# The narrow tile's operand comes from HBM in a group-inner layout, with x in three homes

## The diff under test

xe gets its 32 columns of x from HBM: a fifth transfer of GpSimd's queue in each round reads x_turned, a second copy of x that the host lays out with the group as the innermost dimension, and the ring of xe has four buffers. xe's layout becomes [P, column, group], so TensorE reads one group's weights at a stride of 8 elements. The squares move from VectorE to ScalarE, as an activation Square. x holds three of its four parts at a time: the fourth part goes to the home of the first, once that has been used. In TensorE's loop the two branches of a round become one, the staged products are divided over three of the four places of the first turn, and waits that repeat an earlier one are dropped.

```diff
+X_HOMES = 3
-PARTS = (0, 0, 0, 4, 8, 12, 16, 21, STAGED)
+PARTS = (0, 0, 6, 12, STAGED)
-        x = sb("x", [P, OCTS * OCT, FIELDS])
-        xe = [sb(f"xe{r}", [P, OCT, X_COLS]) for r in range(2)]
+        x = sb("x", [P, X_HOMES * PART_OCTS * OCT, FIELDS])
+        xe = [sb(f"xe{r}", [P, X_COLS, OCT]) for r in range(RING)]
...
             def load_x(n):
...
+                if n >= X_HOMES:
+                    sp.wait_ge(products_made, (n - X_HOMES + 1) * PART_OCTS)
+                    sp.wait_ge(corners_made, (n - X_HOMES + 1) * PART_OCTS)
...
+                pool.dma_start(xe[r][:, 0:FIELDS, :].rearrange("p f g -> p (f g)"), x_turned[:, cols])\
+                    .then_inc(xb_loaded[r], 16)
...
             def products(o):
...
-                corners = xs.rearrange("p (g n i) -> p g i n", g=OCT, i=4)[:, :, 0:4:3, :]
-                if o >= 2:
-                    dve.wait_ge(te_done, o - 1)
-                dve.tensor_tensor(xe[r][:, :, FIELDS:X_COLS].rearrange("p g (c n) -> p g c n", c=2),
-                                  corners, corners, ALU.mult)
...
-            def copy_x(o):
+            def square_corners(o):
                 if o % PART_OCTS == 0:
                     act.wait_ge(x_loaded[o // PART_OCTS], 16)
-                if o >= 2:
-                    act.wait_ge(te_done, o - 1)
-                return act.activation(xe[o % 2][:, :, 0:FIELDS], x[:, o * OCT:(o + 1) * OCT, :], ACT.Copy)
+                if o >= RING:
+                    act.wait_ge(te_done, o - RING + 1)
+                act.activation(xe[o % RING][:, FIELDS:X_COLS, :].rearrange("p (c n) g -> p g n c", c=2),
+                               octet(o).rearrange("p g (n i) -> p g n i", i=4)[:, :, :, 0:4:3], ACT.Square)\
+                    .then_inc(corners_made, 1)
...
-                            last = pe.matmul(te_ps[side * 64:side * 64 + X_COLS, row, i * 64:(i + 1) * 64], xe[r][rows, g, :],
+                            last = pe.matmul(te_ps[side * 64:side * 64 + X_COLS, row, i * 64:(i + 1) * 64], xe[k][rows, :, g],
...
                             with pe.If(turn < 1):
-                                staged_part(2 * k)
+                                staged_part(k)
                             with pe.Else():
                                 if k == 0:
-                                    pe.reg_add(loads, loads, 16 * GROUP_B)
+                                    pe.reg_add(loads, loads, 16 * (GROUP_B + 1))
                                 first_tile(k, rounds, loads, frees, emptied)
-                            with pe.If(turn < 1):
-                                staged_part(2 * k + 1)
-                            with pe.Else():
                                 narrow_tile(k, frees)
                                 second_tile(k)
```

More of the change, by code:

```diff
@@ L46, with k80_kernel @@
 ROW_SETS = SIDE_B // ROW_B
-PARTS = (0, 0, 0, 4, 8, 12, 16, 21, STAGED)
-def k71_kernel(nc, x_dims, w0_turned, w0_rows, w1, out):
+PARTS = (0, 0, 6, 12, STAGED)
+def k80_kernel(nc, x_dims, x_turned, w0_turned, w0_rows, w1, out):
     with ExitStack() as ctx:
@@ L140, in k71_kernel @@
         products_made = sem("products_made")
+        corners_made = sem("corners_made")
         t1_done = sem("t1_done")
@@ L168, in gram_pieces, with octet @@
                 yield rows, slots, own[q, side, :, q * EIGHT * SIDE_B:].rearrange("m (g n) -> m g n", n=width)
+        def octet(o):
+            home = o % (X_HOMES * PART_OCTS) * OCT
+            return x[:, home:home + OCT, :]
         block = ctx.enter_context(nc.Block())
@@ L174, in load_x @@
             def load_x(n):
-                groups = slice(n * PART_OCTS * OCT, (n + 1) * PART_OCTS * OCT)
-                cols = slice(groups.start * FIELDS, groups.stop * FIELDS)
-                sp.dma_start(x[:, groups, :].rearrange("p g f -> p (g f)"), x_dims[:, cols]).then_inc(x_loaded[n], 16)
+                if n >= X_HOMES:
+                    sp.wait_ge(products_made, (n - X_HOMES + 1) * PART_OCTS)
+                    sp.wait_ge(corners_made, (n - X_HOMES + 1) * PART_OCTS)
+                home = n % X_HOMES * PART_OCTS * OCT
+                cols = slice(n * PART_OCTS * OCT * FIELDS, (n + 1) * PART_OCTS * OCT * FIELDS)
+                sp.dma_start(x[:, home:home + PART_OCTS * OCT, :].rearrange("p g f -> p (g f)"), x_dims[:, cols]).then_inc(x_loaded[n], 16)
             def load_w1(k):
@@ L406, in products @@
                 r = o % 2
-                xs = x[:, o * OCT:(o + 1) * OCT, :].rearrange("p g f -> p (g f)")
+                xs = octet(o).rearrange("p g f -> p (g f)")
                 if o % PART_OCTS == 0:
@@ L549, in _ @@
                 if i in (ACROSS - 1, ACROSS):
-                    copy_x(i - ACROSS + 1)
+                    square_corners(i - ACROSS + 1)
             for o in range(OCTS):
@@ L561, in _ @@
                 if o + 2 < OCTS and o + 2 not in LATER:
-                    copy_x(o + 2)
+                    square_corners(o + 2)
                 if o + 1 == CHUNK_OCTS:
                     for later in LATER:
-                        last = copy_x(later)
-                    last.then_inc(te_free, 1)
+                        square_corners(later)
+                    act.wait_ge(corners_made, LATER[-1] + 1)
+                    act.sem_inc(te_free, 1)
             load_gram(CHUNKS - 1)
@@ L607, in near_product @@
                     pe.wait_ge(w_cross_cleared, BLOCKS)
-                pe.wait_ge(w_cross_made, CROSS_OPS[k // 2])
+                if k % 2 == 0:
+                    pe.wait_ge(w_cross_made, CROSS_OPS[k // 2])
                 pe.wait_ge(w1_loaded[k], 16)
@@ L613, in extra_product @@
             def extra_product(e):
-                pe.wait_ge(w_extra_made, 2)
+                if e == 0:
+                    pe.wait_ge(w_extra_made, 2)
                 bank = staged_bank(EXTRA_AT + e)
@@ L621, in far_product @@
             def far_product(k):
-                pe.wait_ge(w_cross_flip_made, 1)
+                if k == 0:
+                    pe.wait_ge(w_cross_flip_made, 1)
                 q, upper = divmod(k, 2)
@@ L627, in across_product @@
             def across_product(n):
-                pe.wait_ge(w_half_made, 2 * HALVES)
+                if n == 0:
+                    pe.wait_ge(w_half_made, 2 * HALVES)
                 k = ACROSS_ORDER[n]
@@ L689, in narrow_tile @@
             def narrow_tile(k, frees):
-                r = k % 2
                 staged_out(0, 1)
@@ L785 @@
     x = np.asarray(r_inputs).reshape(CHUNKS, CHUNK_OCTS, 2, 2, QUAD, 2, FIELDS, DIMS)
-    by_dim = x.transpose(2, 5, 7, 0, 1, 3, 4, 6).reshape(P, OCTS * OCT, FIELDS)
+    by_dim = x.transpose(2, 5, 7, 0, 1, 3, 4, 6).reshape(P, OCTS, OCT, FIELDS)
     w0 = np.asarray(L0_rec_W0)
@@ L799 @@
         "x_dims": by_dim.reshape(P, -1),
+        "x_turned": by_dim.transpose(0, 1, 3, 2).reshape(P, -1),
         "w0_turned": w0.T,
@@ L808 @@
     out = nc.dram_tensor("out", (2 * J, BATCH), F32, kind="ExternalOutput").ap()
-    k71_kernel(nc, *args, out)
+    k80_kernel(nc, *args, out)
     result = run_bass_kernel_spmd(nc, [arrays], core_ids=[0])
```

## The computation

```python
# inputs (512, 32, 32), W0 (1024, 128), W1 (32*128, 128)
x = inputs
for W in (W0, W1):
    z = einsum('bhd,bmd->bhmd', inputs, x).reshape(b, n * prev, k)
    x = einsum('bpd,pj->bjd', z, W)
    res.append(x)
out = sum(concatenate(res, axis=1), axis=-1)     # (512, 256)
```

## Where the time went without the edit

| | |
|---|---|
| time, median of 3 (lowest to highest) | 139.75 us (139.74 to 140.71) |
| the profiled execution, its own time | 139.73 us |
| its span | 137.9 us |
| busy: PE, PEld, DVE, ACT, POOL | 133.2, 101.5, 65.4, 56.8, 36.5 us |
| moved by DMA | 27.29 MB, mean 198 GB/s |
| granted TensorE clock | 1.0 |

### Profiler output for the unedited kernel

The page is one execution under the profiler, slowest core; times in us unless marked ns, Lnnn a source line. Parts: engine busy times, 40 slices in busy tenths (PEclk is TensorE's granted clock), DMA queues, the critical chain, the costliest instruction groups (busy, mean ns, idle before and its releaser), DMA issues.

```text
span 137.9 us, 5352 instructions
## 1 busy us (share of the span) xinstructions
PE 133.2 (97%) x2384; PEld 101.5 (74%) x2384; DVE 65.4 (47%) x126; ACT 56.8 (41%) x95; POOL 36.5 (26%) x77
## 2 busy tenths in 40 slices
PE   6999999999999999999999998999999999999992
PEld 5733344469989994338888886899899988888881
DVE  0760960029999706990799700199998000000000
ACT  3066568668887871000020000388878810000011
POOL 8999000005676765000000000055730000000000
PEclk9999999999999999999999999999999999999999
DMA  3999999983999999389998073111110088346002
GB/s 118 357 373 359 266 251 228 294 285 91 372 329 294 284 336 400 107 314 307 393 441 233 29 226 116 37 60 52 43 38 0 0 171 209 76 136 211 0 0 78
DMA packets 19003, 27.29 MB, mean 198 GB/s; under 512 B 2160, under 2 KB 12144, under 8 KB 18672
## 3 DMA queue, kind: packets, MB, share of 16 engines
q1 hardware_dynamic: 16096, 24.38, 57.1%
q0 software_dynamic: 2048, 2.10, 5.1%
q10 hardware_dynamic: 848, 0.66, 1.4%
HBM read 16.65 MB, written 10.49 MB: 197 GB/s over the span
## 4 chain that ended last, share of the span: by engine, by line
PE 55%; SPq 23%; DMA 18%; issue 1%; ACT 1%; POOL 0%; POOLq 0%
PE t_ps L716 10%; DMA d_te<-te 10%; SPq L230 10%; PE t_ps L672 6%; PE t_ps L683 6%; PE t_ps L724 5%; PE t_ps L610 4%; PE t_ps L625 4%; PE t_ps L632 4%; PE te_ps L698 4%; PE t_ps L603 3%; PE t_ps L739 3%; DMA gram<-d_te 3%; SPq L242 3%; DMA d_flip<-te 3%; SPq L247 2%
## 5 line engine op out<-in xcount | busy, mean ns | idle before, releaser
L349 POOL DMA_DIRECT2D xb<-x_dims x64 | 32.0, 506 | 64.2 <-PE t_ps L685 64.0
L716 PE MATMUL t_ps<-t,v 128*128 128x256 f32 x128 | 28.2, 381 | 0.0
L716 PEld LDWEIGHTS t_ps<-t,v 128*128 128x128 f32 x128 | 24.2, 190 | 4.1 <-issue 0.8
L415 DVE TENSOR_TENSOR z<-x 128x384 f32<-128x384 f32 x16 | 8.9, 555 | 26.5 <-PE t_ps L672 21.7
L434 DVE TENSOR_TENSOR z<-x 128x1024 f32<-128x1024 f32 x16 | 19.6, 1224 | 0.3
L672 PE MATMUL t_ps<-xb,z 64*64 64x64 f32 x1024 | 18.6, 221 | 0.4 <-issue 0.4
L512 ACT ACTIVATE t<-t_ps 128x1024 f32<-128x1024 f32 x16 | 16.4, 1026 | 4.8 <-PE t_ps L672 4.8
L685 PE MATMUL t_ps<-xb,z 128*64 128x64 f32 x256 | 18.3, 225 | 0.0
L683 PE MATMUL t_ps<-xb,z 128*64 128x64 f32 x256 | 18.3, 225 | 0.0
L672 PEld LDWEIGHTS t_ps<-xb,z 64*64 64x64 f32 x1024 | 16.4, 134 | 2.5 <-issue 1.0
L683 PEld LDWEIGHTS t_ps<-xb,z 128*64 128x64 f32 x256 | 16.1, 138 | 1.3
(11 more groups left out here) (68 smaller groups left out, 128.2 us busy)
## 6 DMA issues: line engine op xcount, KB each, us to landing
d_te<-te SPq DMA_DIRECT2D x4, 768.0 KB, 10.0
w_sb<-w SPq DMA_DIRECT2D x8, 256.0 KB, 5.7
x<-x_dims SPq DMA_DIRECT2D x4, 512.0 KB, 7.9
xb<-x_dims POOLq DMA_DIRECT2D x64, 32.0 KB, 4.9
v<-d_row SPq DMA_DIRECT2D x4, 512.0 KB, 5.9
d_row<-te SPq DMA_DIRECT2D x4, 256.0 KB, 3.4
d_flip<-te SPq DMA_DIRECT2D x4, 256.0 KB, 3.5
d_row<-flip SPq DMA_DIRECT2D x2, 512.0 KB, 12.4
```

What stands on the lines that cost most here:

```text
L349: pool.dma_start(xb[r][rows, b, :, :].rearrange("p g f -> p (g f)"), x_dims[rows, cols])\
L716: pe.matmul(cube, v1[:, h, :], t1[:, h, :], start=(h == 0), stop=False)
```

## Expected

Two nearly equal paths, SyncE's transfers and TensorE, were taken to bound the kernel to 85.4 us, then TensorE alone. 139.75 + 2.3 (traffic) - 0.3 (branch) = 141.8 us, range 138.3 to 146.0.

## Timing with the edit

The edit cost 3.4% of the run time.

The changed kernel takes 145.33 us (median of 4 runs) against 140.11 us for the kernel before on the same chips: 1.0339 times as long, 95% interval 1.0287 to 1.0391, some 4.7 us slower by this ratio. The profiled execution took 145.4 us, and its span grew from 137.9 to 143.6 us, by 5.7 us. That is 1.0 us more than the ratio gives: the trace before is of one of that kernel's shortest runs (139.73 us), and its other runs reach up to 141.7 us over all comparisons. So a difference of up to about 1 us between two traces may be mere scatter.

A forecast was written before the change was run, and what follows sets the result against it.

The forecast's parts named there:

- What bounds the kernel: Two nearly equal paths, SyncE's transfers and TensorE, hold it from 27.4 to 85.4 us; after that TensorE alone.
- The added traffic: Software queue: 2.1 MB more; about half, 3.5 us, falls between 28 and 56 us, two thirds, 2.3 us, reaching gram.
- The discount of a third: Before mid-kernel, only two thirds of the 3.5 us of added traffic, 2.3 us, was expected to arrive at gram.
- The strided weights: Narrow tile on TensorE: at half load pace its 0.6 us a round grows by up to 0.5, end at 146 us.
- The branch: The branch taken out was to save perhaps 0.3 us of the small issue gaps.
- Relief of VectorE and ScalarE: Copy of 0.41 us and square of 0.39 us a round taken off; perhaps 0.5 to 1 us before mid-kernel, credited nothing.
- GpSimd's fifth issue: GpSimd's queue: issues of 0.5 us each, a fifth per round, and landing still about fit three rounds of slack.

## Looking back

### Why the prediction was wrong

The main cause of the measured outcome is the added traffic. Loading x's 32 columns from HBM adds 128 KB a round, and TensorE can't end the first half before SyncE's transfers have brought in the Gram part, a tile named gram. In the kernel before, those transfers already filled the stretch from 33 to 56 us, at DMA shares of 0.93 to 1.07, and ended on TensorE's path. A load of the same size into a buffer that nobody reads, added alone to the kernel before, took it to 143.94 us, 1.0267 times, with gram landing 3.6 us later; with rows an eighth as long it took 1.0045 times as long as before. The changed kernel without the load, its operand made on the chip, took 142.11 us (1.0111 times). That is 3.7 us when added, and 3.2 us of the 4.7 us lost when removed.

The second cause is the layout. Added alone to the kernel before, the strided read of the narrow tile's weights cost nearly as much as the load did: 143.91 us, 1.0256 times. What puts it second is how the parts meet in the changed kernel: its first half ends with the transfers, and in its second half the merged branches give back part of the stride's cost. The changed kernel without the stride was not run. An estimate from the traces: with the merged branches and no stride the eight rounds of the second half took 21.24 us, in the changed kernel 23.61 us, so 2.4 us would come back, against the 3.2 us measured for the load. That the load comes first of the two rests on this estimate.

Point by point:

- **Slower, 141.8 us, range 138.3 to 146.0.** The direction was right and the range held 145.33 us, but the loss forecast was 2 us, and 4.7 were measured. The range held it partly by luck: its upper end of 146 us was worked out from weights loaded at half pace, not from more delay by the traffic.
- **What bounds the kernel.** That two paths of nearly one length lead to mid-kernel, and TensorE alone sets the time behind it, was right. The waits for transfers there grew from 0.4 to 1.9 us.
- **The added traffic, booked at 2.3 us: the step that failed first, by its size.** It was worked out as two thirds of the 3.5 us that half of the added bytes took of all 16 engines. Added alone the load delayed gram by 3.6 us and cost 3.7 us of time. With full width kept for the eight loads issued between 34 and 57 us alone, gram was 3.3 us later than with short rows everywhere, though these loads took only 2.7 us more of the engines. The discount of a third had no row behind it, and no run shows such a discount: all of the 3.5 us should have been booked.
- **The strided weights, booked at nothing: the second step that failed.** Half pace was named as a risk, 0.5 us a round, but left out of the sum. With the layout changed alone a weight load of the narrow tile went from 120 to 186 ns (median), a round became 0.3 us longer and the kernel took 1.0256 times as long. The Trainium skill, page "SBUF — State Buffer", section "Door 1: The DMA port swizzle (why `[64,N]` ≈ `[32,N]`)", says that reads that stay within a 16-byte line run at full bandwidth, so float32 can be strided by up to four elements without loss. Here the stride is eight elements, and the loss of 66 ns a load agrees with that. In the full change the cost is only partly seen: the first half's share lies behind the transfers, and in the second half the merged branches give back 1.4 of its 2.4 us.
- **The branch, booked at 0.3 us saved.** Too small: merging alone gave 0.16 us a round and 0.9897 times the time, some 1.4 us. The term was read from the visible issue gaps of 0.2 us at a loop turn. But the gap between first and narrow tile is hidden in the modelled ends of matmuls. The starts of the weight loads show it: from the first load of the first tile to that of the narrow tile 1.08 us before (96.13 to 97.21), 0.93 us in the changed kernel (98.31 to 99.24).
- **Relief of VectorE and ScalarE, no credit.** No credit was right. The changed kernel without the load has the squares back on VectorE and the copy back on ScalarE, and its eight rounds of the second half take the same 23.61 us. On ScalarE there was no relief at all: the prediction struck the copy of 0.41 us and forgot the square of 0.44 us that came in its place. GpSimd's fifth issue fit in, as said: TensorE had no wait for xb or xe in the changed kernel.

The span adds up so: 4.7 us up to mid-kernel, where the transfers end last; in the second half eight rounds at 0.3 us for the stride less about 0.17 us for the branch, 1.0 us as measured (23.61 against 22.65). In the changed kernel gram lands 1.1 us later than with the idle load alone (90.1 against 89.0). That isn't explained; it builds up between the first store of staged products and that of d_extra, and may be no more than the scatter between traces.

### What to carry to other kernels

Where two paths of equal length meet, price a change on each apart. Traffic added where the DMA share was already near 1 cost its whole engine time here, and the same bytes cost nothing after the meeting point. The relief of an engine off both paths, VectorE here, brought nothing where it could be compared, in the second half, and the slower rounds of the first half hid behind the transfers until the load was taken away. Before laying out an operand for a transfer's sake, ask who reads it most often: here 512 weight loads paid for the layout of 16 transfers.

When a change bundles several edits, one may win and be buried: with the two branches of a round merged and nothing else changed, the kernel took 0.9897 times the time of the kernel before (0.9832 to 0.9962).

### What the runs showed of the hardware

- The stride of a weight load cost TensorE time: 64 rows of 48 float32 columns took 120 ns (median) contiguous and 186 ns at 32 bytes' stride, and 32 of them in a row 0.55 against 0.86 us. In the changed kernel, where one branch is gone, the 32 took 0.83 us. ScalarE's copy of 128x256 into that layout went from 408 to 666 ns, while VectorE's product of 128x128 hardly changed, 386 to 399 ns.
- A branch between two groups of matmuls cost TensorE about 0.16 us each time (rounds of 2.78 us with it, 2.62 us without), though the profile gives TensorE as busy there and shows no wait.
- Loads of 128 rows of 1 KB on GpSimd's queue delayed the transfers of SyncE's queue by no less than their own engine time: eight loads at full width took 2.7 us more of the 16 engines than short ones, and gram came 3.3 us later. Rows of 128 B, in the same number as rows of 1 KB in all sixteen rounds, took 1.5 us of the engines for 0.26 MB, and gram came 0.7 us later.
